# A deformable convolution on one core: row copies over three queues, a longer fold, sums behind both products, and ScalarE by pairs

**Profiler page.** The page is one execution under the profiler, slowest core; times in us unless marked ns, Lnnn a source line. Parts: engine busy times, 40 slices in busy tenths (PEclk is TensorE's granted clock), DMA queues, the critical chain, the costliest instruction groups (busy, mean ns, idle before and its releaser), DMA issues.

```text
span 477.8 us, 14528 instructions
## 1 busy us (share of the span) xinstructions
PE 344.6 (72%) x6057; PEld 217.8 (46%) x6058; DVE 332.2 (70%) x625; ACT 269.0 (56%) x508; POOL 156.3 (33%) x218
## 2 busy tenths in 40 slices
PE   0089999495251933899979999979999789992550
PEld 0022334121110311677766777757777567772450
DVE  5363348806440582599995999939999599997156
ACT  1022333113210342889886989958898689893344
POOL 8910000663440000244442444414444235445100
PEclk9988999987655565999997999979999899998565
DMA  6895100575614233210000100001000000000004
GB/s 205 176 233 138 29 1 0 149 175 140 150 38 95 71 92 80 58 43 25 25 25 2 43 25 25 25 4 41 25 20 9 24 5 3 3 3 8 12 1 176
DMA packets 18707, 28.66 MB, mean 60 GB/s; under 512 B 6998, under 2 KB 7573, under 8 KB 18629
## 3 DMA queue, kind: packets, MB, share of 16 engines
q1 hardware_dynamic: 13765, 21.02, 16.5%
q0 software_dynamic: 1632, 3.45, 3.3%
q10 hardware_dynamic: 3246, 3.27, 3.0%
HBM read 8.03 MB, written 5.83 MB: 29 GB/s over the span
## 4 chain that ended last, share of the span: by engine, by line
DVE 51%; PE 22%; SPq 11%; DMA 6%; issue 4%; ACT 2%; ACTq 2%; POOL 1%; DVEq 1%; POOLq 0%
DVE prod L1309 27%; DVE areg L1317 18%; SPq L340 5%; PE ps L582 4%; PE ps L603 4%; SPq L435 4%; PE ps L652 3%; DMA prod<-xpad 2%; PE ps L593 2%; ACTq L340 2%; PE ps L780 2%; SPq L415 2%; PE ps L715 2%; DMA x_sb<-in_x 1%; PE ps L639 1%
## 5 line engine op out<-in xcount | busy, mean ns | idle before, releaser
L559 POOL TENSOR_TENSOR prod<-prod 128x288 f32<-128x288 f32 x128 | 99.9, 801 | 195.1 <-DVE prod L1309 195.1
L1309 DVE TENSOR_TENSOR prod<-ps,hy 128x480 f32<-128x480 f32 (+1 forms) x256 | 139.3, 600 | 33.7 <-PE ps L780 33.7
L780 PE MATMUL ps<-zreg,hx 64*64 64x96 f32 x4608 | 135.9, 252 | 14.9 <-DVE prod L1309 14.9
L780 PEld LDWEIGHTS ps<-zreg,hx 64*64 64x64 f32 x4608 | 112.7, 135 | 34.0 <-DVE prod L1309 26.1
L931 ACT ACTIVATE hx<-ps 128x576 f32<-128x576 f32 x131 | 78.1, 648 | 54.0 <-PE ps L771 30.2
L937 ACT ACTIVATE hx<-hx,rbias 128x576 f32<-128x576 f32 x131 | 95.6, 795 | 0.0
L1317 DVE TENSOR_REDUCE areg<-prod 128x32 f32<-128x576 f32 x128 | 92.6, 747 | 0.9 <-POOL prod L559 0.9
L639 PE MATMUL ps<-preg,sel 26*128 26x288 bf16 x260 | 44.4, 292 | 14.4 <-DMA preg<-wreg 11.7
L1013 ACT ACTIVATE zreg<-ps 128x288 f32<-128x288 f32 x128 | 46.1, 424 | 0.0
L771 PE MATMUL ps<-wzp,sreg 128*128 128x144 bf16 x512 | 44.5, 232 | 0.0
L960 ACT ACTIVATE sreg<-ps,offbc 128x512 f32<-128x512 f32 x8 | 5.5, 687 | 63.5 <-PE ps L652 42.7
(11 more groups left out here) (177 smaller groups left out, 339.3 us busy)
## 6 DMA issues: line engine op xcount, KB each, us to landing
scratch<-zreg SPq DMA_DIRECT2D x12, 240.0 KB, 4.2
sreg<-scratch SPq DMA_DIRECT2D x12, 192.0 KB, 2.5
out<-x_sb SPq DMA_DIRECT2D x8, 256.0 KB, 2.1
areg<-xpad SPq DMA_DIRECT2D x30, 66.0 KB, 2.4
x_sb<-in_x SPq DMA_DIRECT2D x3, 512.0 KB, 4.8
sreg<-scratch SPq DMA_DIRECT2D x4, 336.0 KB, 3.3
hx<-xpad SPq DMA_DIRECT2D x18, 66.0 KB, 4.0
zreg<-xpad SPq DMA_DIRECT2D x18, 66.0 KB, 2.1
```

The costliest lines, as they stand in the source:

```text
L559: pool.tensor_tensor(slots[:, :, 0:2 * KK], slots[:, :, 0:2 * KK], slots[:, :, 4 * KK:6 * KK], ALU.add).then_inc(folded, 1)
L780: return pe.matmul(g_ps(g, h)[u * W:(u + 1) * W, k - TAPS[h][0], :, :], hx[s, (t + u) % 4, k, :], z_sb[s, y + u + k // 3:y + u + k // 3 + ...
L1309: mul = vector.tensor_tensor(pv[:, n0:n1], gv, wv[:, n0:n1], ALU.mult)
```

**Starting point.**

| what | value |
|---|---|
| time of the profiled execution | 479.59 us |
| its span in the profile | 477.8 us |
| mean granted clock of TensorE | 0.859 |
| busy PE / DVE / ACT / POOL | 344.6 / 332.2 / 269.0 / 156.3 us |
| products (L1309, VectorE), x256 | 139.3 us, 600 ns each |
| sums (L1317, VectorE), x128 | 92.6 us, 747 ns each |
| folds (L559, GpSimd), x128 | 99.9 us, 801 ns each |
| row copies' issue (L340) on the sync queue, share of the chain | 5% |
| regroupings' issue (L435) on the sync queue, share of the chain | 4% |

**Computes.**

```python
x = x + _L0_conv_ref(_gn(x), ...)     # 3x3 convolutions times attention maps
x = x + _L1_conv_ref(_gn(x), ...)     # the deformable convolution below

offs = _conv3x3(x, offset_w, offset_b).reshape(Nb, KK, 2, Hh, Ww)
off_y, off_x = (offs[:, :, 0], offs[:, :, 1])
mask = 2.0 * jax.nn.sigmoid(_conv3x3(x, mod_w, mod_b))
sy = off_y + hy[None, None, :, None] + kyy[None, :, None, None]
sx = off_x + wx[None, None, None, :] + kxx[None, :, None, None]
sampled = jax.vmap(per_img)(x, sy, sx).reshape(Nb, C, KK, Hh, Ww)   # bilinear
sampled = sampled * mask[:, None]
out = jnp.einsum('nckhw,ock->nohw', sampled, w) + bias[None, :, None, None]
# then batch norm and relu
```

**Patch.** The row copies are numbered 0 to 11 and spread over the three queues 4/4/4 in the first and 5/2/5 (sync, ScalarE, GpSimd) in the second convolution. On the sync queue the rows of all chunks now stand ahead of the regrouping; the first two quarters are regrouped in one set of nine transfers, so there are 27 in place of 36. The fold takes 13 slots instead of 9 and VectorE sums 14 instead of 18. VectorE's sums of the pair before stand behind both products. The banks of the pairs move to 0 to 3 and those of the samples to 4 to 7; the lead rows no longer wait for the sample banks. ScalarE saves both z rows of a pair in one instruction and makes both tiles' weights in one. `KEPT` is 14.

```diff
-        PAIR_BANKS = (0, 6)
+        PAIR_BANKS = (0, 2)
 ...
-            at = (2 + 2 * u + h) * BANK
+            at = (4 + 2 * u + h) * BANK
 ...
-        LEAD_BANKS = (6, 6, 2, 2, 6, 6)
+        LEAD_BANKS = (0, 0, 2, 2, 0, 0)
 ...
+        SYNC_ROWS, ACT_ROWS, POOL_ROWS = range(0, 4), range(4, 8), range(8, 12)
+        SYNC_ROWS2, ACT_ROWS2, POOL_ROWS2 = range(0, 5), range(5, 7), range(7, 12)
+
+        def replicate(eng, c, rows, homes, done):
+
+            for n in rows:
+                b, dy = n // 3, n % 3
                 r = c * CH_ROWS + PAD_T - 1 + dy
                 eng.dma_start(homes[c][dy * C:(dy + 1) * C, b, :],
 ...
-            rows_for(0, 1, 2)
+            rows_for(0, 1, 2, 3)
             store_parts(0)
-            rows_for(3, 4)
+            rows_for(4, 5)
             store_parts(1)
-            rows_for(5)
-            regroup_offsets(0)
-            rows_for(6)
+            rows_for(6, 7)
+            regroup_offsets(0, 2, 0)
             store_parts(2)
-            rows_for(7)
-            regroup_offsets(1)
 
             sync.wait_ge(off_ready, NCH)
             sync.wait_ge(xparts_stored, 16 * B * (NQ - 1))
             load_piece(0, 0)
+            regroup_offsets(2, 3, PX_DMAS)
             store_parts(NQ - 1)
+            regroup_offsets(3, 4, 2 * PX_DMAS)
             for q in range(1, NQ):
-                if q < 3:
-                    regroup_offsets(NQ - 3 + q)
 ...
-                    pool.tensor_tensor(slots[:, :, 0:2 * KK], slots[:, :, 0:2 * KK], slots[:, :, 4 * KK:6 * KK],
+                    moved = 3 * KK - KEPT
+                    pool.tensor_tensor(slots[:, :, 0:2 * moved], slots[:, :, 0:2 * moved], slots[:, :, 2 * KEPT:6 * KK],
                                        ALU.add).then_inc(folded, 1)
 ...
-            pe.wait_ge(px_ready, 16 * (1 + 3 * PX_DMAS))
+            pe.wait_ge(px_ready, 16 * (1 + 2 * PX_DMAS))
+            pe.wait_ge(off_saved, NCH)
             distance(0, 0, PAIR_BANKS[0])
 ...
                 for j in range(ZLEAD):
-                    if j == 2:
-
-                        pe.wait_ge(g_used, b * HH + CREDIT)
                     if j >= 4:
 ...
-                    for u in range(2):
-
-                        if t >= 2:
-                            act.wait_ge(g_ready, t + 3)
-                        act.wait_ge(dist_made, t + u + 3)
-                        act.wait_ge(zrow_made, t + u + 3)
+                    both = ps[:, :].rearrange("p (a h n) -> p a h n", h=2, n=BANK)[:, 0:2, :, :]
+                    slot = (t + 2) % 4
+
+                    if t >= 2:
+                        act.wait_ge(g_ready, t + 3)
+                    act.wait_ge(dist_made, t + 4)
+                    act.wait_ge(zrow_made, t + 4)
+                    for u in range(2):
                         distance(t + u + 2, PAIR_BANKS[u])
-                    for u in range(2):
-                        act.activation(z_sb[:, y + u + ZLEAD, :].rearrange("p (h n) -> p h n", h=2),
-                                       zt_ps(PAIR_BANKS[u]), ACT.Copy).then_inc(zrow_saved, 1)
-                    for u in range(2):
-
-                        act.wait_ge(dist_ready, t + u + 4)
-                        weights(t + u + 2)
+                    act.activation(z_sb[:, y + ZLEAD:y + ZLEAD + 2, :].rearrange("p u (h n) -> p u h n", h=2),
+                                   both[:, :, :, KK * HALF:KK * HALF + ZH], ACT.Copy).then_inc(zrow_saved, 2)
+
+                    act.wait_ge(dist_ready, t + 5)
+                    act.activation(dist[:, slot:slot + 2, :], dist[:, slot:slot + 2, :],
+                                   ACT.Relu, bias=rbias[:, 0:1], scale=-1.0).then_inc(hx_ready, 2)
 ...
             def weigh(i, turn):
 
                 b, y = i // (HH // 2), i % (HH // 2)
-                if turn == 0 and i >= 2:
-                    vector.wait_ge(acc_ready, 2 * (i - 1))
                 vector.wait_ge(g_ready, 2 * i + turn + 1 + 3)
                 for g in range(2):
+                    if turn == 0 and i >= 2:
+                        vector.wait_ge(acc_ready, 2 * (i - 2) + g + 1)
 ...
-                                     .rearrange("p (a n e) -> p a e n", a=C // 2, e=2)[:, :, :, 0:2 * KK],
+                                     .rearrange("p (a n e) -> p a e n", a=C // 2, e=2)[:, :, :, 0:KEPT],
                                      AX.X, ALU.add).then_inc(acc_ready, 1)
 
             for i in range(NT // 2):
                 weigh(i, 0)
+                weigh(i, 1)
                 if i > 0:
                     add_up(i - 1, 0)
                     add_up(i - 1, 1)
-                weigh(i, 1)
```

More of the change, by code:

```diff
@@ L38 @@
 ZSLOTS = HH + ZLEAD
+KEPT = 14
 X_ENDS = (0, 2, 4, 6, 7, 8)
@@ L334, in conv_deform_kernel @@
         block = ctx.enter_context(nc.Block())
-        def replicate(eng, c, b, homes=xrep, ready=xrep_ready, last=xrep_last):
-            for dy in range(3):
+        SYNC_ROWS, ACT_ROWS, POOL_ROWS = range(0, 4), range(4, 8), range(8, 12)
[3 more added lines that the diff above has]
+                b, dy = n // 3, n % 3
                 r = c * CH_ROWS + PAD_T - 1 + dy
@@ L341, in replicate, with replicate2 @@
                               xpad[b * C:(b + 1) * C, r:r + CH_ROWS, :].rearrange("c r x -> c (r x)"))\
-                    .then_inc((last if b == B - 1 else ready)[c], 16)
-        def replicate2(eng, c, b):
+                    .then_inc(done[c], 16)
+        def replicate2(eng, c, rows, done=rep2_ready):
             eng.wait_ge(norm2, c + 1)
@@ L348, in replicate2 @@
                 eng.wait_ge(cv_ready, REUSES[c] + 1)
-            replicate(eng, c, b, xrep2, rep2_ready, rep2_last)
+            replicate(eng, c, rows, xrep2, done)
         FAR = H + 2
@@ L392, in _ @@
                 sync.wait_ge(norm1, (c + 1) // 2 + 1)
-                replicate(sync, c, 0)
-                replicate(sync, c, 1)
+                replicate(sync, c, SYNC_ROWS, xrep, xrep_ready)
             sync.wait_ge(zeroed, 2)
@@ L425, in load_piece, with regroup_offsets @@
                 sync.dma_start(xs_sb[NPART * C:P128, f0:f1], rows[0:C, :]).then_inc(xs_loaded, 16)
-            def regroup_offsets(q):
+            def regroup_offsets(q0, q1, counted, taps=range(KK)):
                 n = 2 * CH_ROWS * W
[L430 to L436, removed]
+                g, at = q0 // 2, q0 % 2 * n
+                sync.wait_ge(px_ready, 16 * (1 + counted))
+                sync.wait_ge(tp_saved, q1 + CREDIT)
+                for k in taps:
+                    sync.dma_start(px[g * NXP:(g + 1) * NXP, k, at:at + (q1 - q0) * n],
+                                   tpart[k * NXP:(k + 1) * NXP, q0 * n:q1 * n]).then_inc(px_ready, 16)
             def rows_for(*chunks):
                 for c in chunks:
-                    for b in range(2):
-                        replicate2(sync, c, b)
-            rows_for(0, 1, 2)
+                    replicate2(sync, c, SYNC_ROWS2)
+            rows_for(0, 1, 2, 3)
             store_parts(0)
-            rows_for(3, 4)
+            rows_for(4, 5)
             store_parts(1)
-            rows_for(5)
-            regroup_offsets(0)
-            rows_for(6)
+            rows_for(6, 7)
+            regroup_offsets(0, 2, 0)
             store_parts(2)
-            rows_for(7)
-            regroup_offsets(1)
             sync.wait_ge(off_ready, NCH)
@@ L500, in _ @@
                 pool.wait_ge(norm1, (c + 1) // 2 + 1)
-                replicate(pool, c, 3)
+                replicate(pool, c, POOL_ROWS, xrep, xrep_last)
             def split_low_rows(q):
@@ L521, in _ @@
             for c in range(3):
-                replicate2(pool, c, B - 1)
+                replicate2(pool, c, POOL_ROWS2, rep2_last)
             pool.wait_ge(norm2, NCH)
             split_low_rows(0)
-            replicate2(pool, 3, B - 1)
-            replicate2(pool, 4, B - 1)
+            replicate2(pool, 3, POOL_ROWS2, rep2_last)
+            replicate2(pool, 4, POOL_ROWS2, rep2_last)
             split_low_rows(1)
-            replicate2(pool, 5, B - 1)
-            replicate2(pool, 6, B - 1)
+            replicate2(pool, 5, POOL_ROWS2, rep2_last)
+            replicate2(pool, 6, POOL_ROWS2, rep2_last)
             split_low_rows(2)
-            replicate2(pool, 7, B - 1)
+            replicate2(pool, 7, POOL_ROWS2, rep2_last)
             split_low_rows(3)
@@ L565, in _ @@
             pool.wait_ge(reach_ready, 2)
-            pool.wait_ge(px_ready, 16 * (1 + NQ * PX_DMAS))
+            pool.wait_ge(px_ready, 16 * (1 + 3 * PX_DMAS))
             far_rows(pool, lambda b, y, n: None, far_stage)
@@ L575, in conv_chunk @@
             def conv_chunk(c, u):
-                pe.wait_ge(xrep_ready[c], 16 * 3 * (B - 1))
-                pe.wait_ge(xrep_last[c], 16 * 3)
+                pe.wait_ge(xrep_ready[c], 16 * (len(SYNC_ROWS) + len(ACT_ROWS)))
+                pe.wait_ge(xrep_last[c], 16 * len(POOL_ROWS))
                 rows = xrep[c].rearrange("p b (r x) -> p b r x", x=XC)
```

(19 more changed lines are left out.)

**Predicted.** The prediction took VectorE to set the pace in the sampling loop, at 3.45 us a pair. Savings of 11 (pairs), 6 (changes of image) and 12 us (offset stage) from 480 gave 451 us, 80% range 437 to 467.

**Effect.** Change in run time: -10.9%.

The changed kernel takes 425.32 us, the median of four runs (422.81 to 425.59), beside 478.14 for the kernel before (here the median of four, the three of above and one more): a ratio of 0.8915, with a 95% interval of 0.8824 to 0.9007, or some 53 us less. The profiled execution took 425.59 us and its span is 423.8, 54.0 shorter than before.

| stage | before, us | after, us | less |
|---|---|---|---|
| start to the first product of the second convolution | 95.4 | 90.2 | 5.2 |
| from there to the first distance, ahead of the first image's lead rows (offset stage) | 91.5 | 67.3 | 24.2 |
| from there to the end of the last fold (loop) | 250.5 | 226.1 | 24.4 |
| from there to the end | 40.4 | 40.2 | 0.2 |

What follows compares the result with a forecast made beforehand.

Steps and rivals of the forecast that it cites:

- The offset stage: Between second convolution's start and sampling loop: 12 us back from TensorE waits of 15.3 (copied rows) and 11.7 (regrouped offsets).
- The first convolution: In the first convolution the prediction expected no gain.
- The pair in the loop: Sampling loop: one pair of rows falls from 3.45 to 3.28 us; over 64 pairs this saves 11 us.
- ScalarE by pairs: Sampling loop: ScalarE needs some 3.0 us a pair but starts only behind both z rows; three engines almost level.
- The place of the sums: Sampling loop: sums behind both products leave room for two of GpSimd's longer folds; no separate saving was given.
- The fold: GpSimd's fold in the sampling loop: expected to grow from 0.80 to 1.15 us with 13 slots instead of 9.
- The changes of image: Three changes of image in the loop, VectorE still for about 7 us: 2 us less each, 6 in all.
- The feared other side: GpSimd's five row transfers a chunk delay the second convolution some 10 us, the loop stays at 3.45 us: 486 us.

**Why the prediction was right in direction and too small in size.**

The direction was right: 451 us were forecast from 480, 425.3 came, below the range of 437 to 467. The gain was 53 us, not 29. It came from two stages in like parts: the offset stage gave 24.2 us, the sampling loop 24.4; the first convolution gave 5. The main cause in the offset stage is the order of the sync queue: the copied rows of a chunk no longer stand behind a regrouping and behind stores that wait for late results (19.5 us come back with the old order). In the loop it is that TensorE waits for VectorE neither in each pair nor at the changes of image. Put on in this order, the edits of banks, lead rows and ScalarE together gave 9.7 us, the sums behind both products 9.5 and the longer fold 5.2.

- **The offset stage, forecast 12, measured 24.2: the step that failed.** The prediction added one wait of 15.3 us for copied rows to 11.7 us for regrouped offsets and took 12 of these 27 back. The waits for rows inside the second convolution were 31.1 us in all, not 15.3: the one it used was the longest of four. Two of the others, 9.8 us together, stood in the very list that it read; the fourth, 6.0 us, lay ahead of the list's start at 120 us. The four fell to two of 10.1, which gives 21.0. TensorE's chunks (24 products each) got faster besides: the eight took 33.9 us before and 28.6 after, for chunks behind long waits ran wholly or partly at half the granted clock (up to 5.35 us; 2.78 where TensorE had been at work). The prediction gave that no term. From 131 to 153 us the granted clock was 0.50 before, which is 1.2 GHz. The Trainium skill, "TensorE: Matmul & The Clock Gate", section on the HAM clock gate, states two levels of the clock, 1.2 and 2.4 GHz; the two lengths of a chunk agree with it, with a ratio of 1.92. The wait for regrouped offsets at the end gave 2.0 only, and the whole way from the last chunk to the loop, with that wait in it, grew by 3.2 (21.1 to 24.3 us). Two sets of nine regroupings of about 7 us each are issued on it in either kernel; in the changed one, by its chain, the second starts only once a store issued behind the first has landed, at 148.3 us.
- **Its cause was named rightly: rows stood behind regroupings and stores on the sync queue.** With the old order of that queue put back alone the kernel took 444.85 us, 19.5 more, and the waits for rows were 29.0 us again: 14.5 behind a regrouping, 6.7 and 6.5 behind stores, and 1.2. With the old spread over the queues put back alone it took 430.04 us, 4.7 more, nearly all of it in the first convolution. The fewer regrouping transfers show no gain: the wait for regrouped offsets was 9.6 us with 36 of them and 9.7 with 27. The offset stage took 67.3 us with the whole change, 85.8 with the old order, 68.2 with the old spread and 91.5 in the kernel before. The two alone make up 19.4 of the 24.2 us; both together were not put back, and where the other 5 come from is not shown (the same stage, unchanged, took 65.6 to 70.6 us from trace to trace).
- **The first convolution, forecast nothing, measured 5.2.** Twelve copies a chunk, six on one queue, let the second chunk's rows land late (TensorE waited 1.55 us and ran the next products slowly, 4.16 us for 24 in place of 3.26). That chunk starts at 30.8 us, which the chain shows as the stage's start; the first chunk starts at 24.4. With four copies on each queue the first starts at 23.4 and the second without a wait at 28.5.
- **The pair in the loop, forecast 3.28 us, measured 3.25, but with another limit.** Sums over 14 slots were priced at 0.27 us a pair less, and the two together fell by 0.28 (two means of 747 and of 608 ns); the price rested on about 1 ns an element, a slope that sums of one length could not show, and it came out at 1.09. Yet VectorE was not what set the pair then, so that the pair came out so near is in part luck. By the chain it is TensorE and ScalarE taking turns on the only set of banks for distances and z rows. With nine slots folded that turn stayed at 3.25 us, and the kernel took just 3.0 us more, its loop 5.2.
- **ScalarE by pairs cost time.** The prediction saw that ScalarE would start only behind both z rows and called the engines level. With ScalarE by single tiles the pair takes 3.06 us and the kernel 415.53 us, 9.8 less (its loop 10.1 less). Pairing cut ScalarE's own steps (the weights from 1.46 to 1.27 us a pair, the saves of z rows from 0.72 to 0.66), but its start came 0.25 us later, and that lay in the turn.
- **The place of the sums was undersized.** It was booked as room for the longer fold. With nine slots folded, moving the sums from between the products to behind both took the kernel from 438.81 to 428.33 us, and the loop from 240.7 to 231.25. An image takes 55.6 us in place of 57.9: VectorE's pair falls only from 3.45 to 3.38 us, 1.2 in 16 pairs, but TensorE no longer waits for it and runs ahead at 3.25, so that VectorE stands still for 1.45 us at a change of image in place of 2.60. With 13 slots folded and the sums between, it takes 458.58 (one run): both sums of a pair wait for GpSimd. The fold was foreseen at 1.15 us and measured 1.08.
- **The changes of image, forecast 2 us each, gave about 4.** An image took 61.92 and 62.52 us, of which 16 pairs of 3.45 leave 6.7 and 7.3; after it took 54.94, and 16 of 3.25 leave 2.9. The lead rows' wait for VectorE (1.80 us) went, and so did the slow products behind it (four distances 0.93 to 1.11 us at the three changes before, 0.65 after). The loop with the old fold and the old place of the sums, the other edits kept, took 240.7 us beside 250.5 at the same 3.45 us a pair, so that these 9.7 us are gained at the changes and at the loop's start and end. The missing wait, the moved banks and the pairing were not tried apart here.
- **The feared other side did not come.** The fear was that five row copies a chunk on GpSimd would hold the second convolution back. They did not: for chunk 6, the longest wait left, its transfers were issued by 117.1 us, those on the sync queue by 122.9, and TensorE started on it at 124.9.

**What to carry to other kernels.**

A queue that issues in order should hold what is ready early ahead of what waits for late results: here a regrouping and stores ahead of ready rows cost 19.5 us. Add up all waits of a stage, from its first to its last product, before pricing what a change may give back; and add the slow products behind each wait. Before two instructions are made into one, look at who waits for their first input and their output: the merged steps saved ScalarE 0.25 us a pair, but its later start, in the turn of two engines on a single set of banks, cost the kernel 9.8 us.

**What was unexpected of the hardware.**

A cast of VectorE in the offset stage took twice its time beside GpSimd's work on SBUF. From the changed kernel's timeline, GpSimd:

```profile
104.21 1.73 POOL L520 TENSOR_TENSOR zreg<-prod,zreg 128x640 bf16<-128x640 f32 x1
```

and VectorE, the same cast beside it and, later, alone:

```profile
104.82 1.77 DVE L1250 CAST areg<-prod 128x288 f32 x1
...
134.93 0.80 DVE L1250 CAST areg<-prod 128x288 f32 x1
```

The cast ends 0.65 us after GpSimd's instruction does (106.59 and 105.94), about its own length of 0.80, as if it had waited for it. GpSimd's instruction is slower too, 1.73 us beside 1.40 for the same one at 93.50. The Trainium skill, "SBUF — State Buffer", section "SBUF: two separate sides", calls the port pair that both engines use "an exclusive lock", held for a whole instruction; the cast's rows agree. This cast lies on the chain that ends in the changed kernel's 6.1 us wait for rows. In the loop the products, with one of their operands in PSUM, show no such price: four took 2.14 us beside folds of 9 slots and 2.15 beside folds of 13.
